# A product of 256 columns on TensorE at the end of each pair of chunks 1 to 15 of the first attention

**Profile.** How to read it: one execution, slowest core, us unless ns; L and a number is a source line. 1 busy time by engine, 2 the same in 40 slices (tenths; PEclk the granted TensorE clock), 3 DMA queues, 4 the chain that set the end, 5 groups by cost and what they waited for, 6 DMA issues and landing times. The chain is left out here.

```text
span 398.6 us, 8262 instructions; the slowest of 8 cores (395.4 to 398.6 us)
## 1 busy us (share of the span) xinstructions
PE 344.2 (86%) x2986; PEld 192.1 (48%) x2986; DVE 318.2 (80%) x750; ACT 194.5 (49%) x566; POOL 181.3 (45%) x213
## 2 busy tenths in 40 slices
PE   2695886778999899999999999887989979999886
PEld 1232443443666566655555555543544434446533
DVE  3887499999887988988888878969967577776594
ACT  1277100104377668878888676322112367766311
POOL 7993266664579969685344355110011544400000
PEclk9899589999955899999999999999999999999999
DMA  7940000000000000000000000000000000000000
GB/s 187 262 158 0 3 0 0 0 0 2 1 2 3 1 4 2 2 2 2 2 3 2 2 2 2 2 2 0 0 0 2 0 0 2 2 1 2 2 0 13
DMA packets 3754, 6.69 MB, mean 17 GB/s; under 512 B 1611, under 2 KB 2635, under 8 KB 3499
## 3 DMA queue, kind: packets, MB, share of 16 engines
q1 hardware_dynamic: 3603, 5.92, 5.0%
q0 software_dynamic: 112, 0.26, 0.4%
HBM read 6.05 MB, written 0.13 MB: 15 GB/s over the span
## 5 line engine op out<-in xcount | busy, mean ns | idle before, releaser
L850 PE MATMUL path_s<-keep_z,path_bdq 64*64 64x32 f32 (+59 forms) x480 | 75.0, 430 | 2.1 <-ACT keep_prob L926 2.1
L842 PE MATMUL path_z<-keep_z,path_bdh 64*64 64x32 f32 (+58 forms) x472 | 70.2, 423 | 0.0
L783 DVE COPY keep_probT<-path_t 128x128 f32<-128x128 f32 (+3 forms) x128 | 56.5, 483 | 14.7 <-PE path_t L860 14.7
L926 ACT ACTIVATE keep_prob<-path_s,path_nmax 128x8 f32<-128x8 f32 (+42 forms) x128 | 61.2, 481 | 11.7 <-DVE path_nmax L948 9.8
L948 DVE TENSOR_REDUCE path_nmax<-path_s 128x1 f32<-128x8 f32 (+42 forms) x128 | 54.9, 429 | 4.4
L914 ACT COPY keep_z<-path_z 128x8 f32<-128x8 f32 (+61 forms) x124 | 44.0, 371 | 23.1 <-PE path_z L842 20.6
L860 PE MATMUL path_t<-keep_ident,keep_prob 128*128 128x128 f32 x320 | 52.9, 298 | 0.7 <-DVE keep_probT L783 0.7
L860 PEld LDWEIGHTS path_t<-keep_ident,keep_prob 128*128 128x128 f32 x320 | 35.4, 147 | 24.3 <-issue 13.7
L664 PE MATMUL sweep_v<-keep_probT,keep_same 128*128 128x512 f32 (+7 forms) x64 | 28.9, 580 | 13.6 <-DVE keep_probT L579 13.6
L842 PEld LDWEIGHTS path_z<-keep_z,path_bdh 64*64 64x64 f32 x472 | 29.5, 151 | 22.7 <-issue 15.4
L533 POOL TENSOR_TENSOR path_bdh<-keep_seen,keep_same 128x256 f32<-128x256 f32 x30 | 25.7, 856 | 28.6 <-PE path_s L850 28.3
(11 more groups left out here) (265 smaller groups left out, 655.1 us busy)
## 6 DMA issues: line engine op xcount, KB each, us to landing
keep_wqkvT<-in_wqkvT SPq DMA_DIRECT2D x1, 1536.0 KB
keep_wg<-in_wg SPq DMA_DIRECT2D x1, 704.0 KB
start_qkvb<-in_qkvb SPq DMA_DIRECT2D x1, 512.0 KB, 5.0
keep_b_v<-in_b_v SPq DMA_DIRECT2D x1, 512.0 KB
keep_woT<-in_woT SPq DMA_DIRECT2D x1, 512.0 KB
start_wmod<-in_wmod SPq DMA_DIRECT2D x2, 192.0 KB, 5.5
start_wmod<-in_wmod SPq DMA_DIRECT2D x1, 384.0 KB, 6.2
keep_wd<-in_wd SPq DMA_DIRECT2D x1, 352.0 KB
```

The source lines that it names most:

```text
L783: nc.vector.tensor_copy(probT[r][kb % 2][:, 0:j, i % BCH, :], ps_t[n % 2][:, 0:j * P].rearrange("p (j f) -> p j f", f=P))\
L842: ins = nc.tensor.matmul(ps_z[n % 2][rows, 0:C * i], block_h(r, i // BCH)[rows, i % BCH, :], now[rows, :], start=True, stop=True)
L850: ins = nc.tensor.matmul(ps_s[n % 3][rows, 0:C * i], block_q(r, i // BCH)[heads, i % BCH, :], now[heads, :], start=True, stop=True)
L926: nc.scalar.activation(prob[r][i % BCH][:, 0:size(i)], ps_s[n % 3][:, 0:size(i)], ACT.Exp, bias=nmax[:, col:col + 1], accum_out=rsum[:, co ...
```

**Old kernel.**

| | us |
|---|---|
| median of 3 runs | 400.28 (398.96 to 427.25) |
| the profiled execution | 400.4 |
| its span, slowest core (5) | 398.6 |
| spans of the 8 cores | 395.4 to 398.6 |
| TensorE busy, matmul records | 344.2 (86%) |
| VectorE busy | 318.2 (80%) |
| ScalarE busy | 194.5 (49%) |
| GpSimd busy | 181.3 (45%) |

**Reference program.**

```python
Mw  = where(strict, einsum('bhtd,bhsd->bhts', wh, wh) * bh[..., None], 0.0)
rhs = where(strict, einsum('bhtd,bhjd->bhtj', wh, kh) * bh[..., None], 0.0)
Bmat = solve_triangular(Mw + eye(t), rhs, lower=True)
qk = einsum('bhid,bhjd->bhij', qh, kh)
qw = where(incl, einsum('bhid,bhtd->bhit', qh, wh), 0.0)
logits = where(incl, (qk - einsum('bhit,bhtj->bhij', qw, Bmat)) * SCALE, -1e30)
p = softmax(logits)
o = einsum('bhij,bhjd->bhid', p, vh)
```

**Modification.** After the `turn` calls of a pair, for the pairs of chunks 1 to 15 (`pair` counts both groups, so 2 to 30), TensorE waits until the moved keys of group 0 of this pair are copied out of `ps_z[0]`, and then runs one product of 256 columns (identity by `wqkvT`) into that bank. The next pair's product of moved keys for group 0 overwrites it.

```diff
@@ -747,6 +747,7 @@
         LT = 2
+        AWAKE_CHUNKS = 2 * C
         values_at = {pos[r, k * BCH + BCH - 1] + LT + NG: (r, k) for r, k in v_blocks}
@@ -898,6 +899,9 @@
                     for n in both:
                         if LT <= n < S + LT:
                             turn(n - LT)
+                    if NG <= pair < NG * AWAKE_CHUNKS:
+                        pe.wait_ge(z_copied, z_before(pair + 1))
+                        nc.tensor.matmul(ps_z[0][:, 0:2 * P], keep["ident"][:], keep["wqkvT"][:, 0, 0:2 * P], start=True, stop=True)
                 spread_sums(1)
                 spread_sums(0)
                 stay_awake(nc, keep, ps_s[0], 2)
```

**Predicted.** Core 5's half clock at the loop's start was taken to delay L133, which waits for GpSimd. Holding the clock, less GpSimd's 0.8 us delay, gains 1.1 us: 400.3 to 399.2 us, range 397.0 to 402.8 us.

**Effect.** Change in run time: -0.26%.

| | before | changed |
|---|---|---|
| median, 20 runs each | 399.99 us (398.76 to 427.25) | 398.94 us (397.98 to 407.49) |
| profiled execution | 400.4 us | 399.58 us |
| its span, slowest core | 398.6 us (core 5) | 397.8 us (core 2) |

The ratio is 0.9974, with an interval of [0.9961, 0.9986]: 1.0 us faster, where 1.1 were forecast, and within 2%. Ratios, and the mean clocks given further down, leave out executions in which the cores of a die ran disturbed, so that a ratio can differ from the quotient of two medians. The agreement of the two numbers is better than that of the steps behind them, as the rows show.

A forecast was written before the change was run, and what follows sets the result against it.

The forecast's parts named there:

- The clock is held: TensorE in the first third of path_attention's loop, 110 to 130 us: the added products keep its clock at 1.00.
- the clock falls anyway: Rival: at the low clock a product costs 0.86 us where TensorE is full; about 410 us, chance 0.07.
- falls and comes back: Rival: the clock falls and returns a few pairs later; gain and price cancel, about 400.3 us, chance 0.08.
- A product takes 0.43 us: Price on TensorE of each 256-column product at the upper clock, two records of 0.215 us; fifteen are 6.45 us.
- TensorE's work is 22.1 us: TensorE over 16 loop steps: 15.6 us plus 6.45 us of products, so VectorE reaches L133 22.1 us after chunk 1.
- GpSimd is delayed by 0.8 us: Six products ahead of chunk 7's scores, a third unabsorbed, delay GpSimd 0.8 us (bounds nothing and 2.6); L133 at 23.3 us.
- the absorbed share: Part of the products' 6.45 us falling into TensorE's unused time in the loop's start, put at 4.4 us.
- full cost: Rival: nothing is absorbed; VectorE reaches L133 26.5 us after chunk 1, 402.4 us in all, chance 0.22.
- loads not overlapped: Rival: two weight loads of 0.19 us add to each product, 5.7 us more; 403.7 us, chance 0.03.
- Everything after L133 stays: After VectorE's largest-value step of the weight rounding, core 5's time is unchanged, so its 1.1 us gain there carries through.
- the long L135 goes too: Rival: no late core keeps the 1.90 us L135; core 5 gains 1.7 us more, 397.5 us, chance 0.14.
- The sum: Core 5's L133 starts at 23.3 instead of 24.37 us after chunk 1: 1.1 us less, 400.3 to 399.2 us.

**Why the prediction came out as it did.**

**The clock is held.** As put; 24 of 24 core executions, against one of eight and five of eight without the products, and none with the wait alone. The rivals "the clock falls anyway" and "falls and comes back" didn't come to pass with 256 columns in 15 pairs; with 128 columns one core in eight fell and came back some 10 us later (36.73 us to chunk 22), and with two products half of them fell.

**A product takes 0.43 us.** The last transposes of the pair of chunk 10 in core 0 before:

```profile
117.09 0.49 PE L860 MATMUL path_t<-keep_ident,keep_prob 128*128 128x128 f32 x2
```

Chunk 11 followed them by 117.52 - 117.09 = 0.43 us; now it is 122.28 - 121.41 = 0.87. The product takes 0.44 us, and nothing is left for loads that would not overlap. In the section "Part 3: Packing small matmuls — row/col tiling" of the page "TensorE: Matmul & The Clock Gate", the Trainium skill has a load overlap only a product on other rows; the 0.44 us of this kernel speak against it, as did.

**TensorE's work is 22.1 us.** VectorE was ready for L133 at 24.03 - 0.82 = 23.2 us, 1.1 more. The pair of chunk 10 is as put (122.28 - 120.97 = 1.31 us), so the step that failed is the one that took it for all 16 and left no waits beside the work. Two pairs hold 1.0 us of it, the others cancel but for the rest. In core 2, from the start of chunk 1 to that of chunk 2, and from chunk 13 to chunk 14, each with the weight load of the second score product between them:

```profile
107.86 0.23 PE L843 MATMUL path_z<-keep_z,keep_probT 64*64 64x8 f32 x2 [0.40 <-PEq L572]
...
108.67 0.20 PEld L851 LDWEIGHTS path_s<-keep_z,keep_probT 64*64 64x64 f32 x4 [0.50 <-ACT keep_prob L930]
...
109.69 0.23 PE L843 MATMUL path_z<-keep_z,keep_probT 64*64 64x16 f32 x2
...
124.96 0.31 PE L843 MATMUL path_z<-keep_z,path_bdh 64*64 64x104 f32 x2
...
125.64 0.19 PEld L851 LDWEIGHTS path_s<-keep_z,path_bdq 64*64 64x64 f32 x4 [0.31 <-ACT keep_prob L930]
...
127.34 0.31 PE L843 MATMUL path_z<-keep_z,path_bdh 64*64 64x112 f32 x2
```

The first takes 1.83 us where 1.3 were counted, the other 2.38 where 1.3 + 0.57 = 1.87 were, and in both the second score product still waits for an exponential (0.50 and 0.31 us). The term would have decided had it grown past L151, as it did with 512 columns.

**GpSimd is delayed by 0.8 us.** This term was mis-sized: 2.41 - 0.91 = 1.5 us were measured. It took the absorbed share as 4.4 of 6.45 us, 68%. Chunk 17 came 23.21 - 20.06 = 3.15 us later, so 51% were absorbed over the whole, and ahead of chunk 7 it was (2.6 - 1.5) / 2.6, some 40%. L133 came at 24.03 where 23.3 was forecast, with a wait of 0.82 for L151 where 1.2 was, and the gain over core 5's 24.37 was 0.3 us, not 1.1. By itself this error puts the forecast 0.7 us too low.

**The rivals of full cost and of loads not overlapped.** Neither came: half of the product time was absorbed, and L133 stayed 2.5 us ahead of the 26.5 of full cost.

**Everything after L133 stays.** This failed, and it was held against "the long L135 goes too", which had 0.14. The reason given against that rival, that one core which keeps it is enough, assumed that the start of L133 would still vary. It doesn't: VectorE waits for L151 in every core, so L133 and with it L135 start at a fixed place in GpSimd's sequence, 0.55 us into an instruction, and take 0.33 us. In the cores before that came without a wait for L151 VectorE's own pace set that place, and it fell on a seam or up to 0.2 us behind one. L133 to chunk 22 is 10.42 us everywhere, 1.65 us less than in core 5.

**The sum.** For a core like core 5 it should have been 1.1 us and was 24.37 - 24.03 + 1.65 = 2.0. The median, which is that of the slowest core, fell by 1.05. The likely reason, argued from two profiles and not shown for the 20 executions, is that the others gained 0.1 or lost 1.5 and that the start of the loop differs by 3 us between cores (105.83 to 108.79 now): what is left when the worst case is cut off is the next core. That the 1.1 forecast is what came out is luck. GpSimd's delay was put 0.7 us too small, the 1.65 us of L135 were left out, and the step from a core to the chip, which takes back 0.9 of the 2.0, was not taken at all.

**What to carry to other kernels.**

Filler that holds a clock is needed where the queue is narrow: four products at the loop's start held it as far as fifteen did up to 130 us, two did not, and each product ahead of the instruction that feeds the slowest chain is paid for on another engine. Price it by that engine's wait, here the row of the third blocks, not by an average over the stretch. With eight cores, ask of each core which events it met (a fall, a lost seam, a late start) before taking the slowest one for the kernel: the gain of the change is that of the whole set. And a gain of 1 us in 400 needs to be measured more than once: the ratio was 0.9974 and 0.9975 in two measurements and 0.9998 in a third, on another chip, with the same loop to 0.05 us.

**What the runs showed of the hardware.**

- The same small instruction, L135 of 88 x 32, took 0.17 to 1.9 us, by where it starts against GpSimd's instructions of 0.85 us: 0.17 us in eight of eight cores that started it while GpSimd ran nothing, up to the end of the running instruction when it started 0.45 us or more into it (0.33 us from 0.55 us on), and 0.17 or 1.5 to 1.9 us when it started between 0.03 us ahead of a seam and 0.24 us behind it. In the Trainium skill, page "SBUF — State Buffer", section "Who interferes with whom", a `tensor_scalar` can enter a mode in which it and a GpSimd instruction exclude each other for a whole instruction. The 0.17 us beside an idle GpSimd and the 0.33 us that end at a seam agree with it; the 1.70 us do not, as they span two GpSimd instructions. The L135 of 128 x 22 waited for one, 0.78 us from 0.10 us into it, so that the start alone does not say when it is two.
- On one chip cores ran at 0.81 in the second attention, in each of four executions, on another for 90 us in one execution of the kernel before, and in the others the windows there show 1.00 or short falls. The Trainium skill, page "TensorE: Matmul & The Clock Gate", section "Part 1: The HAM clock gate (the "warmup" mystery)", has this share, 13/16, for the whole of a die on which three or more cores run dense products. The number agrees. The whole die does not in the kernel before: from 310 us on cores 4 and 5 were at 0.81 and cores 6 and 7, of the same die, at 1.00. Why one chip shows it so much more often stays open.
- In the kernel before, seven of eight cores lost the clock between 108 and 112 us in one execution and three of eight in another, with the same code.
